# Attention scores from two fp32r parts, two heads at partitions 0 and 64, in an eight-batch transformer layer

## The edit

Queries and keys are kept in two fp32r parts instead of three bf16 ones, with three products (high by high, high by low, low by high) instead of six. The stack of a head is 48 rows, 50 with the two rows of maxima; one head of a pair sits at partitions 0 to 49 and the other at 64 to 113. Away from the first and last batches the matmuls of both heads are issued alternately into the two banks, after both banks are released, and one semaphore increment of two reports them; in those batches each head waits for its own bank. A tile of 128 columns is widened to 256. The steps "mid" and "last" go. A memset of ones over the whole key stack on VectorE at the start replaces the later one on GpSimd. The copies of the maxima are split by head parity, four per round instead of two. The order tables are set anew; the tables of the steady state are cut below, except for the fill's.

```diff
-PAIR_OF_ONES = 1 + 0x3F80 * 2.0 ** -23
 SCALE = DK ** -0.5
 
 
-Q_PARTS = (0, 0, 1, 1, 0, 2)
-K_PARTS = (0, 1, 0, 1, 2, 0)
+Q_PARTS = (0, 0, 1)
+K_PARTS = (0, 1, 0)
 STACK = DK * len(Q_PARTS)
 SHIFTED = STACK + 2
+HALF = P // 2
+HEADS = (0, 2, 1, 3)
 
 
...
-        {1: ["K0"], 3: ["K1"], 6: ["Q0"], 8: ["Q1"]},
-        {},
-        {},
-        {0: ["n0", "n1", "n2", "n3", "n4", "n5"], 1: ["n6", "n7"], 2: ["n8"], 4: ["n9"], 5: ["n10"],
-         7: ["mT", "n11", "n12"], 9: ["n13"]},
+        {2: ["K0"], 5: ["K1", "Q0"], 9: ["Q1"]},
+        {},
+        {},
+        {0: ["n0", "n1", "n2", "n3", "n4", "n5", "n6"], 1: ["n7", "n8"], 2: ["n9"], 3: ["mT"], 4: ["n10"],
+         9: ["n11", "n12", "n13"]},
     ],
     "SCALAR": [
-        {0: ["K0", "K1", "mid K0", "Q0", "mid K1", "Q1", "mid Q0", "mid Q1"]},
-        {},
-        {},
-        {0: ["mT", "shift"]},
+        {0: ["K0", "K1", "Q0", "Q1"]},
+        {},
+        {},
+        {0: ["mT"], 6: ["shift"]},
     ],
     "VECTOR": [
         {0: ["K0", "K1", "Q0", "Q1"]},
...
-        {0: ["K0", "K1", "mid K0", "Q0", "mid K1", "Q1", "mid Q0", "mid Q1"]},
-        {},
-        {},
-        {0: ["mT", "shift"]},
+        {0: ["K0", "K1", "Q0", "Q1"]},
+        {},
+        {},
+        {0: ["mT"], 6: ["shift"]},
     ],
     "VECTOR": [
         {0: ["K0", "K1", "Q0", "Q1"]},
...
-        {0: ["last K0", "last K1", "last Q0", "last Q1"]},
+        {},
...
-        qk_stack = sb("qk_stack", [P, 2, GROUPS, GH, S], bf16)
+        qk_stack = sb("qk_stack", [P, 2, GROUPS, GH // 2, S], fp32r)
...
-        qk_part = sb("qk_part", [P, 6, KD, S], bf16)
-        q_part, k_part = qk_part[:, 0:3], qk_part[:, 3:6]
-        rest = sb("rest", [P, 2, S], fp32)
+        qk_part = sb("qk_part", [P, 4, KD, S], fp32r)
+        q_part, k_part = qk_part[:, 0:2], qk_part[:, 2:4]
...
-        shift = sb("shift", [GH * QT, 2, 2, P], bf16)
+        shift = sb("shift", [32 + GH * QT, 2, P], fp32r)
...
+        def wait_low_parts(eng, b):
+
+            for name in qk_order(b - 1):
+                wait_released(eng, b - 1, b - 1, round_of(b - 1, name), name)
+
         def load_product(queue, g, e, i):
 
             pq, pk = Q_PARTS[i], K_PARTS[i]
             rows = slice(DK * (2 * g + e), DK * (2 * g + e + 1))
-            queue.dma_start(qk_stack[DK * i:DK * (i + 1), :, g, 2 * e:2 * e + 2, :].rearrange("p a h n -> p a (h n)"),
-                            qk_part[rows, pq:pk + 4:pk + 3 - pq, :, :].rearrange("p a c n -> p a (c n)"))\
+            queue.dma_start(qk_stack[HALF * e + DK * i:HALF * e + DK * (i + 1), :, g, :, :]
+                            .rearrange("p a h n -> p a (h n)").bitcast(fp32),
+                            qk_part[rows, pq:pk + 3:pk + 2 - pq, :, :].rearrange("p a c n -> p a (c n)").bitcast(fp32))\
                  .then_inc(stack_loaded[g][e], 16)
 
         def load_shift(queue, g, parity):
             for part in range(2):
-                queue.dma_start(q_stack[STACK + part:STACK + part + 1, g, :, :].rearrange("o h (t n) -> o (h t) n", t=QT),
-                                shift[:, parity, part, :]).then_inc(shift_loaded[g], 16)
+                for e in range(2):
+                    row = HALF * e + STACK + part
+                    queue.dma_start(q_stack[row:row + 1, g, :, :].rearrange("o h (t n) -> o (h t) n", t=QT).bitcast(fp32),
+                                    shift[32 * parity + 2 * QT * e:32 * parity + 2 * QT * (e + 1), part, :].bitcast(fp32))\
+                         .then_inc(shift_loaded[g], 16)
 
...
+                sp.wait_ge(ones_built, 1)
                 sp.wait_ge(qk_hi, 4 * (b + 1))
                 for e in halves:
                     load_product(sp, g, e, 0)
-                sp.wait_ge(qk_mid, 4 * (b + 1))
+                wait_low_parts(sp, b)
                 for e in halves:
-                    for i in range(1, 6):
-                        if i == 4:
-                            sp.wait_ge(qk_lo, 4 * (b + 1))
+                    for i in (1, 2):
                         load_product(sp, g, e, i)
 
...
-            def last_part(it, rep, name):
-                j, c = qk_order(rep).index(name), int(name[1])
-                part = q_part if name[0] == "Q" else k_part
-                pool.wait_ge(qk_mid, 4 * (it + 1) + j + 1)
-                nc.gpsimd.tensor_tensor(part[:, 2, c, :], rest[:, j % 2, :], part[:, 1, c, :],
-                                        ALU.subtract).then_inc(qk_lo, 1)
-
...
-                        pool.wait_ge(qk_lo, 4)
-                        nc.gpsimd.memset(k_stack[STACK:P].rearrange("p g h n -> p (g h n)").bitcast(fp32),
-                                         PAIR_OF_ONES).then_inc(ones_built, 1)
-                        pool.wait_ge(ones_built, 1)
...
-            def middle_part(it, rep, name):
-                j, c = qk_order(rep).index(name), int(name[1])
-                part = q_part if name[0] == "Q" else k_part
-                wait_released(act, it, rep, round_of(rep, name), name)
-                nc.scalar.activation(part[:, 1, c, :], rest[:, j % 2, :], ACT.Copy).then_inc(qk_mid, 1)
-
...
                     j, c = qk_order(rep).index(name), k
                     part, bias = (q_part, bq_col) if name[0] == "Q" else (k_part, bk_col)
                     dve.wait_ge(qk_hi, 4 * (it + 1) + j + 1)
-                    after(dve, qk_lo, 4 * (it + 1) + j - 1)
-                    nc.vector.scalar_tensor_tensor(rest[:, j % 2, :], src, bias[:, c:c + 1], part[:, 0, c, :],
-                                                   ALU.add, ALU.subtract).then_inc(free, 1)
+                    nc.vector.scalar_tensor_tensor(part[:, 1, c, :], src, bias[:, c:c + 1],
+                                                   part[:, 0, c, :].bitcast(fp32), ALU.add,
+                                                   ALU.subtract).then_inc(free, 1)
...
+            nc.vector.memset(k_stack.bitcast(fp32), 1.0).then_inc(ones_built, 1)
...
+            def both_halves(tiles, paired):
+
+                if paired:
+                    return [(e, tile) for tile in tiles for e in range(2)]
+                return [(e, tile) for e in range(2) for tile in tiles]
+
             def scores_for_maxima(m, s):
                 b, g = m // GROUPS, m % GROUPS
-                if s in (0, 2):
-                    pe.wait_ge(stack_loaded[g][s // 2], 96 * (b + 1))
-                after(pe, nat_read, SLOTS * m + s - 1)
-                bank = scores[:, s % 2, :]
+                if s % 2:
+                    return
+                if s == 0:
+                    for e in range(2):
+                        pe.wait_ge(stack_loaded[g][e], 48 * (b + 1))
+                paired = b > 0
+                after(pe, nat_read, SLOTS * m + s - (not paired))
                 if s < 4:
-                    tiles = [(s, 3, 0)]
+                    tiles = [(s // 2, 3, 0)]
                 elif s < 8:
-                    tiles = [(s - 4, 2, 0), (s - 4, 0, 384)]
+                    tiles = [(s // 2 - 2, 0, 0), (s // 2 - 2, 2, 128)]
                 else:
-                    tiles = [(2 * (s - 8), 1, 0), (2 * (s - 8) + 1, 1, 256)]
-                for h, qt, at in tiles:
-                    w = P * (qt + 1)
-                    last = nc.tensor.matmul(bank[:, at:at + w], q_stack[0:STACK, g, h, P * qt:P * qt + P],
-                                            k_stack[0:STACK, g, h, 0:w], start=True, stop=True)
-                last.then_inc(nat_full, 1)
+                    tiles = [(0, 1, 0), (1, 1, 256)]
+                for e, (c, qt, at) in both_halves(tiles, paired):
+                    w = max(P * (qt + 1), 2 * P)
+                    rows = slice(HALF * e, HALF * e + STACK)
+                    if not paired and e == 1 and (c, qt, at) == tiles[0]:
+                        last.then_inc(nat_full, 1)
+                        after(pe, nat_read, SLOTS * m + s)
+                    last = nc.tensor.matmul(scores[:, e, at:at + w], q_stack[rows, g, c, P * qt:P * qt + P],
+                                            k_stack[rows, g, c, 0:w], start=True, stop=True)
+                last.then_inc(nat_full, 2 if paired else 1)
 
             def scores_for_exp(it, rep, r, s):
                 n = 4 * it + r
+                if s % 2:
+                    return
                 if rep == 0 and r == 0 and s == 0:
                     pe.wait_ge(ones_built, 1)
                 if s == 0:
-                    pe.wait_ge(shift_loaded[r], 32 * (it + 1))
-                after(pe, exp_done, SLOTS * n + s - 1)
-                bank = scores_T[:, s % 2, :]
+                    pe.wait_ge(shift_loaded[r], 64 * (it + 1))
+                paired = 0 < rep < BATCHES - 1
+                after(pe, exp_done, SLOTS * n + s - (not paired))
                 if s < 4:
-                    tiles = [(s, 0, 0)]
+                    tiles = [(s // 2, 0, 0)]
                 elif s < 8:
-                    tiles = [(s - 4, 1, 0), (s - 4, 3, 384)]
```

(75 more changed lines are left out.)

## The computation

```python
def layer(query, key, values, ...):            # key = values = ctx
    q = (query @ Wq + bq).reshape(b, s, 16, 16).transpose(0, 2, 1, 3)
    k = (key @ Wk + bk).reshape(b, s, 16, 16).transpose(0, 2, 1, 3)
    v = (values @ Wv + bv).reshape(b, s, 16, 16).transpose(0, 2, 1, 3)
    scores = jnp.einsum('bhqd,bhkd->bhqk', q, k) / jnp.sqrt(jnp.float32(16))
    scores = jnp.where(j < i, scores, -1e30)
    attn = softmax(scores).at[:, :, 0, :].set(0.0)
    ctx = jnp.einsum('bhqk,bhkd->bhqd', attn, v).transpose(0, 2, 1, 3).reshape(b, s, d)
    x = layer_norm(query + ctx @ Wo + bo, ln1_g, ln1_b)
    ffn = jax.nn.relu(x @ W1 + b1) @ W2 + b2
    return layer_norm(x + ffn, ln2_g, ln2_b)
```

## Where the time went without the edit

| | before |
|---|---|
| median time, 3 runs | 619.85 us (619.06 to 620.98) |
| time of the profiled execution | 622.01 us |
| its span | 620.3 us |
| TensorE matmul (PE) busy | 567.9 us (92%) |
| TensorE weight load (PEld) busy | 383.8 us (62%) |
| VectorE (DVE) busy | 456.3 us (74%) |
| ScalarE (ACT) busy | 364.6 us (59%) |
| GpSimd (POOL) busy | 327.4 us (53%) |
| mean granted TensorE clock | 0.967 |
| matmuls | 4078 |

### Profiler output for the unedited kernel

One profiled execution on the slowest core, in us unless ns is written; L12 is line 12 of the kernel. 1 busy time (PEld: TensorE's weight loads), 2 busy tenths in 40 slices (PEclk: granted clock), 3 DMA queues, 4 the chain that ended last, 5 costly groups with the idle time before them and its releaser, 6 DMA issues.

```text
span 620.3 us, 12327 instructions
## 1 busy us (share of the span) xinstructions
PE 567.9 (92%) x4078; PEld 383.8 (62%) x4078; DVE 456.3 (74%) x1608; ACT 364.6 (59%) x650; POOL 327.4 (53%) x455
## 2 busy tenths in 40 slices
PE   7369789999999999999999999999999999999786
PEld 4044244747775677747775677747775676556776
DVE  3467676887789777986789777986789767934755
ACT  5326554778366853777366853877366844585260
POOL 5926236652485634952485635852494624525671
PEclk9669988999999999999999999999999999989989
DMA  8671745163315513173315513273315313110001
GB/s 264 131 152 24 165 77 102 31 142 52 52 36 131 104 30 82 30 176 52 52 36 128 104 31 82 35 171 52 54 35 109 63 29 77 35 35 2 17 18 35
DMA packets 39071, 47.10 MB, mean 76 GB/s; under 512 B 11232, under 2 KB 22368, under 8 KB 39008
## 3 DMA queue, kind: packets, MB, share of 16 engines
q1 hardware_dynamic: 38592, 45.90, 34.7%
q10 hardware_dynamic: 416, 0.41, 0.3%
HBM read 16.65 MB, written 4.19 MB: 34 GB/s over the span
## 4 chain that ended last, share of the span: by engine, by line
PE 61%; DVE 21%; issue 6%; ACT 4%; DMA 3%; POOL 2%; ACTq 1%; SPq 0%; POOLq 0%; DVEq 0%
PE scratch L1027 36%; DVE scores L881 8%; PE o_ps L1086 8%; PE scores_T L1069 8%; PE scores L1050 7%; PE scratch L1093 2%; DVE stat L899 2%; DVE maxima L881 2%; ACT x_T_hi L800 2%; DMA qk_stack<-shift 2%; DVE y L921 1%; DVE hid_lo L976 1%; DMA x_in<-in_x_T_dram 1%; DVE x_T_lo L934 1%; DVE y L981 1%
## 5 line engine op out<-in xcount | busy, mean ns | idle before, releaser
L881 DVE CUSTOM_DVE_ANT_0 scores<-scores,mask 128x384 f32<-128x384 f32 (+3 forms) x512 | 239.1, 513 | 64.5 <-PE scores L1050 63.4
L761 ACT ACTIVATE probs<-scores_T 128x512 f32<-128x512 f32 x320 | 181.0, 597 | 118.6 <-PE scores_T L1069 116.4
L618 POOL TENSOR_SCALAR_AFFINE_SELECT probs<-probs 128x512 f32<-128x512 f32 x128 | 80.5, 642 | 181.3 <-ACT probs L761 181.2
L1050 PE MATMUL scores<-qk_stack 96*128 96x384 bf16 (+3 forms) x512 | 122.5, 314 | 16.4 <-DMA qk_stack<-qk_part 9.1
L1069 PE MATMUL scores_T<-qk_stack 98*128 98x384 bf16 (+3 forms) x512 | 119.6, 308 | 10.3 <-ACT probs L761 5.7
L1050 PEld LDWEIGHTS scores<-qk_stack 96*128 96x128 bf16 x512 | 40.8, 100 | 74.9 <-DVE maxima L881 32.6
L1086 PE MATMUL o_ps<-probs,v_aug 128*32 128x512 f32 (+3 forms) x1024 | 86.4, 446 | 0.0
L1069 PEld LDWEIGHTS scores_T<-qk_stack 98*128 98x128 bf16 x512 | 41.6, 99 | 56.9 <-issue 24.5
L1027 PE MATMUL scratch<-w_hi,hid_hi 128*128 128x256 f32 x256 | 75.3, 294 | 1.4 <-ACT hid_hi L800 1.4
L1027 PE MATMUL scratch<-w_lo,hid_hi 128*128 128x256 f32 x256 | 72.4, 283 | 0.0
L1027 PE MATMUL scratch<-w_hi,hid_lo 128*128 128x256 f32 x256 | 72.2, 282 | 0.0
(11 more groups left out here) (128 smaller groups left out, 1055.3 us busy)
## 6 DMA issues: line engine op xcount, KB each, us to landing
qk_stack<-qk_part SPq DMA_DIRECT2D x378, 64.0 KB, 2.4
x_in<-in_x_T_dram SPq DMA_DIRECT2D x8, 512.0 KB, 4.1
c_in<-in_ctx_T_dram SPq DMA_DIRECT2D x7, 512.0 KB, 5.4
y<-in_x_dram SPq DMA_DIRECT2D x7, 512.0 KB, 3.4
out_dram<-z SPq DMA_DIRECT2D x14, 256.0 KB, 5.1
probs<-in_L_xattn_W_dram SPq DMA_DIRECT2D x1, 1024.0 KB, 9.6
qk_stack<-shift SPq DMA_DIRECT2D x60, 4.0 KB, 1.7
c_in<-in_ctx_T_dram SPq DMA_DIRECT2D x2, 256.0 KB, 3.0
```

Source lines behind the costliest of these rows:

```text
L618: nc.gpsimd.affine_select(out=part, in_=part, compare_op=ALU.is_gt, fill=0.0, base=0, pattern=[[0, GH], [1, P]], channel_multiplier=-1).th ...
L761: nc.scalar.activation(dst, bank, ACT.Exp, scale=SCALE).then_inc(exp_done, 1)
L881: last = nc.vector.tensor_tensor_reduce(bank[:, at:at + w], bank[:, at:at + w], earlier, 1.0, LOWEST, ALU.add, ALU.max, top[:, h, qt:qt + 1])
L1050: last = nc.tensor.matmul(bank[:, at:at + w], q_stack[0:STACK, g, h, P * qt:P * qt + P], k_stack[0:STACK, g, h, 0:w], start=True, stop=True)
```

## On the chip

The kernel now needs 4.2% more time.

The changed kernel took 645.68 us (median of 4 runs, 642.94 to 649.20) beside 619.45 us for the kernel before: 1.0415 times, 95% interval 1.0384 to 1.0447, slower by 26.2 us.

A forecast was written before the change was run, and what follows sets the result against it. The prediction took TensorE's pace to bound most of a batch's period, with VectorE leading in one part. From 620 us it took 26 for sharing the array and gave back 10: 604 us, range 590 to 621.

The forecast's parts named there:

- Scores bound the kernel in part: On the chain, mostly set by TensorE's pace, scores are 7% and 8%, about 93 us of 620.
- The gain of sharing the array, 26 us: Scores matmuls of two heads run at once on both array halves; 26 us saved, the middle of 42 and 11.
- 45% as the best case: If both array halves work at once, some 45% of the scores' 93 us goes, or 42 us.
- the pace of weight loads as the worst, 11 us: Pairs of two-matmul heads load four weight sets; at 0.12 us per load with its matmul, only about 11 us go.
- Giving back 10 us for joint waits and VectorE's stretch: Pairs wait until both banks are read, and faster scores don't shorten the stretch VectorE leads; some 10 us given back.
- ScalarE's and GpSimd's savings: ScalarE loses the middle parts and GpSimd the last parts of the split, but neither engine leads; no size given.
- The prologue, 2 us less: Two parts instead of three ahead of the first stack save an estimated 2 us, which VectorE's ones fill may take back.
- The other side, 632 us if the halves do not overlap: Wider tiles, 4-byte weight loads and lost alternation cost about 15 us on TensorE, plus VectorE waits; chance of slower 0.16.

## Afterwards

### Why the prediction was wrong

**The measured outcome.** The change made the kernel slower, 645.68 us against 619.45. The main cause is that the scores matmuls now use half of the array's rows. That alone, in the otherwise unchanged kernel before (48 rows contracted instead of 96 and 98), made it 676.74 us, 57 us more. It costs in two ways: a pause at each passage between half-row and full-array matmuls, in every batch, and a lower TensorE clock in the first batch. Running two heads side by side pays for this and a little more: the changed kernel is 22.8 us faster than the same kernel with all 128 rows contracted and no overlap (668.49 us). That doesn't cover the rest of the change, which without half rows and overlap adds 48.6 us to the kernel before: costlier widened fp32r matmuls, waits for two banks at once, and a later start. In the profiled executions 16.1 of the 25.1 us of longer span had come by the first key projection of the third batch, early in the scores of the second; 3.2 us came in the five batches after it, and 5.8 us behind them. With a separate wait for each bank those five batches were 4.1 us shorter than before the change, while 17.4 us had come before them: what stays is mostly the start.

**Scores bound the kernel in part: right.** TensorE's pace set most of the chain, and scores were about 93 us of it. They stayed there at 9% and 8% of a longer span.

**The gain of sharing the array, 26 us: the step that failed.** I took 45% as the best case and the pace of weight loads as the worst, 11 us, and gave the passage in and out of half rows no price. The overlap itself is real: two 512-column matmuls took 0.24 us as the second pair of a visit (a visit is one or two pairs of scores matmuls between other products), and 0.45 us with all rows contracted. But the first pair of a visit took 0.43 us and the 24-matmul product behind it 3.07 us instead of 2.87. So a visit of two pairs costs 0.87 us instead of the 0.88 us of four slots before, and 0.99 us with four matmuls in each pair. As an estimate from these numbers, a batch of 20 visits pays up to 20 x 0.39 = 7.8 us for the passages, while 24 pairs save 0.20 us and 16 save 0.14 us, 7.0 us in all. Over an undisturbed steady period, from one batch's first key projection to the next's, the gain was 0.3 us of 69.3, and 0.9 us where each bank was waited for alone: by that an estimated 7 us in eight batches, not 26. The Trainium skill, TensorEngine Tiling (Array Packing), Key Properties, states that changing the tiling mode drains TensorE, while different tiles run in parallel; the trace agrees on the second (0.24 against 0.45 us), and on the first for passages to and from full-array products (about 0.2 us each way); going on from half rows to products on 32-column tiles no pause showed, eight taking 1.00 us against 0.99 before.

**The clock: not in the sum at all.** Between 40 and 160 us TensorE spent 13.3 us at half clock before and 52.4 us after, 39 us more, worked out from the granted clock of windows of 2 us. The whole of it would be worth 19.5 us if TensorE alone set the pace. With 48 rows contracted only in the first batch, the kernel before took 635.12 us, 15.7 us more, with 54.7 us at half clock; about 6 us of that are the pauses of one batch, since with 48 rows in every batch each of the others cost 5.9 us, which leaves about 10 us for the clock, as an estimate. With all rows contracted in the first batch, the changed kernel's time at half clock fell to 15.2 us, and its first key projection of the third batch began 9.2 us earlier, even without overlap in the first. Its median was nevertheless 645.23 us. The lead was partly lost again in later batches with clock dips: from 160 to 500 us the time at half clock was 20.5 us, against 10.2 in the changed kernel. Such dips came in all four of the kernels run that wait for both banks at once in these batches, half rows or not (6.8 to 20.5 us), and in none of the four that don't (0.0 us). Why they grew here is open. So the clock's share in the final 26 us isn't settled; what is measured is 9.2 us early in the second batch, with the pauses and the overlap of the first batch in it.

**Giving back 10 us for joint waits and VectorE's stretch: right in kind, near in size.** With each head waiting only for its own bank, and one head's matmuls all issued before the other's, the kernel took 638.12 us, 7.6 us less, and TensorE's waits for the maxima between 150 and 550 us fell from 14.8 to 2.0 us. With joint waits in the first and last batches too it took 653.40 us, 7.7 us more. ScalarE's and GpSimd's savings, 17 and 37 us of busy time, seem to have bought nothing, as the two engines held 4% and 2% of the chain before; no run shows it alone.

**The prologue, 2 us less (not in the sum): wrong sign.** The first maxima scores came at 23.52 us instead of 23.31, so one part less in the chain of copies gained nothing: the copies carry the same bytes, and the wait for them was 8.84 us against 8.51. The first exponential scores came at 42.27 us instead of 37.80. The timeline of TensorE, of the kernel before and then of the changed one:

```profile
23.31 1.03 PE L1050 MATMUL scores<-qk_stack 96*128 96x512 bf16 x2 [8.51 <-DMA qk_stack<-qk_part]
...
37.80 0.58 PE L1069 MATMUL scores_T<-qk_stack 98*128 98x512 bf16 x1 [3.41 <-DMA qk_stack<-shift]
```

```profile
23.52 0.80 PE L1053 MATMUL scores<-qk_stack 48*128 48x512 f32 x2 [8.84 <-DMA qk_stack<-qk_part]
...
42.27 0.80 PE L1079 MATMUL scores_T<-qk_stack 50*128 50x512 f32 x2 [5.77 <-DMA qk_stack<-shift]
```

Splitting the copies of the maxima by head parity doubled them. Before, ScalarE issued two in 1.22 us and TensorE waited 3.41 us for them; after, four issues took 3.93 us and the wait 5.77 us.

```profile
33.10 1.22 ACTq L478 DMA_DIRECT2D qk_stack<-shift  x2
```

```profile
34.22 3.93 ACTq L486 DMA_DIRECT2D qk_stack<-shift  x4
```

The issues also began 1.1 us later, and no run put the two copies back alone. The changed kernel with all rows contracted showed the same late start (42.57 us), so half rows are not its reason.

**The other side, 632 us if the halves do not overlap: the right side for the wrong reason.** They do overlap. With no overlap at all the changed kernel took 668.49 us, 49 us more than the kernel before, so the widened tiles, the lost alternation and the later start were worth more than the 15 us I gave them: a pair of four fp32r matmuls, each head's of 256 and 384 columns, took 0.59 us without overlap, against 0.44 us for its two bf16 slots. The 16 such pairs of a batch make 19 us of it, as an estimate.

### What to carry to other kernels

Before you count on half-array matmuls in ones and twos between full-array products, price the passage in and out (here 0.2 us and 0.2 us a visit) beside the overlap (here 0.21 us a pair). By these numbers longer visits would pay; no run here tried them. Price the clock too: in a stretch whose other work is small, fewer rows can run at half clock although PE looks busy, so read the granted clock of each stretch and not the mean. If two results are made together, still let each wait for its own bank: the overlap was the same and 7.6 us came back.

### What the runs showed of the hardware

- TensorE's clock stayed at 1.2 GHz through 30 us in which PE was busy for 27.51 us, with scores of 48 rows and the products with the values; with 96 and 98 rows in the same order the same stretch (80 to 110 us) had a mean granted clock of 0.88. The Trainium skill, TensorE: Matmul & The Clock Gate, in "What's actually happening", says that the gate is set by how busy PE has been; here the profile's busy time did not tell it: it was 27.51 us at the low level and 26.69 us where the clock was 0.88.
- The pause at a passage shows without any overlap or change of format: in bf16 with 48 rows, 0.32 us instead of 0.22 for the first slot behind full-array products, and 3.07 us instead of 2.92 for the product behind. Going on to the products with the values, themselves on 32-column tiles, cost nothing: eight took 1.00 us, as before the change (0.99 us). The way back did, with all rows contracted too: 0.32 us instead of 0.22 for a bf16 slot and 0.67 instead of 0.45 for an fp32r pair.
- Two fp32r matmuls on different row halves ran together (0.24 us instead of 0.45) even when all of one head's were issued before the other's.
